# A node stage of a graph network: softmax denominators inverted once per head through DRAM, and columns kept tile by tile

## The edit

For turns 0 to 3 the denominators are inverted as before, on 128 partitions. For turns 4 to 24, one row per head (8 x 10,500) goes to DRAM when the stage begins, comes back on 112 partitions, is inverted in two halves of 375 columns, is written to DRAM, and is read turn by turn with each head's row on 16 partitions. Within the stage, `r_T` is written tile by tile by ScalarE; `n1`, `out2_T` and `sum2_T` follow in that order; TensorE then reads contiguous tiles. `hn_T` stays in node order, since it is stored, and GpSimd copies it into `hn_tiles` for the product with `w_src`; that copy stands in GpSimd's order behind `new_x` of the following turn.

```diff
+    AT_PLACE = 4
+    APART = N - AT_PLACE * TURN
+    COMPACT = 112
+    den_heads = dram("den_heads", (HEADS, APART))
+    inverse_heads = dram("inverse_heads", (HEADS, APART))
...
+    def tile_of(columns, s):
+        return columns[:, s * NT:(s + 1) * NT]
+    def in_node_order(columns):
+        return columns[:, 0:TURN].rearrange("c (s p) -> c p s", p=NT)
+    def node_order(columns):
+        return columns.rearrange("c (p s) -> c p s", s=WIDE)
...
 # sync engine
+                    sp.dma_start(den_heads, acc[0:HEADS, 1, AT_PLACE * TURN:N]).then_inc(den_out, 16)
                     fold(w_out_raw[:], t["L1_gnn_Wo"])
...
+                    sp.wait_ge(den_out, 16)
+                    sp.dma_start(compact[:], compact_rows(den_heads)).then_inc(den_back, 16)
+                    def load_inverse(n):
+                        wait(sp, conv_ready, n - 2)
+                        at = (n - AT_PLACE) * TURN
+                        source = bass.AP(inverse_heads.tensor, inverse_heads.offset + at, [[0, HD], [APART, HEADS], [1, TURN]])
+                        sp.dma_start(inverse[n % 3][:], source).then_inc(inverse_in[n % 3], 16)
                     for k in range(STEPS):
+                        if k == 1:
+                            sp.wait_ge(compact_inverted, 2)
+                            sp.dma_start(compact_rows(inverse_heads), compact[:]).then_inc(inverse_out, 16)
+                        if k == 2:
+                            sp.wait_ge(inverse_out, 16)
+                            load_inverse(AT_PLACE)
+                        if k >= 2 and AT_PLACE < k + 3 < TURNS:
+                            load_inverse(k + 3)
...
 # GpSimd
+                    def deal_h2(n):
+                        pool.wait_ge(hn_ready, n + 1)
+                        wait(pool, zs_ready, n - 1)
+                        nc.gpsimd.tensor_copy(in_node_order(hn_tiles[n % 2]), node_order(hn_T[n % 2][:])).then_inc(hn_dealt, 1)
                     shift_x(0)
-                    for n in range(TURNS):
-                        new_x(n)
+                    for n in range(TURNS + 1):
+                        if n < TURNS:
+                            new_x(n)
+                        if n:
+                            deal_h2(n - 1)
                         if n + 1 < TURNS:
                             shift_x(n + 1)
...
 # VectorE
                     def normalise(n):
-                        dve.wait_ge(inverted, n + 1)
+                        if n < AT_PLACE:
+                            dve.wait_ge(inverted, n + 1)
+                            by = acc[:, 1, cols(n)]
+                        else:
+                            dve.wait_ge(inverse_in[n % 3], 16 * len(range(n, AT_PLACE - 1, -3)))
+                            by = inverse[n % 3][:]
...
+                    def invert_compact(m):
+                        part = compact[:, m, :]
+                        dve.wait_ge(den_back, 16)
+                        nc.vector.tensor_scalar(part, part, EPS_SM, None, ALU.add).then_inc(compact_shifted, 1)
+                        dve.wait_ge(compact_shifted, m + 1)
+                        nc.vector.reciprocal(part, part).then_inc(compact_inverted, 1)
...
-                        if there(k + 2):
+                        if k + 2 < AT_PLACE:
                             invert(k + 2)
+                        if k < 2:
+                            invert_compact(k)
 # ScalarE
-                        nc.scalar.activation(r_T[n % 2][:], r_T_ps, ACT.Identity, bias=b_res[:]).then_inc(r_ready, 1)
+                        nc.scalar.activation(in_node_order(r_T[n % 2]), node_order(r_T_ps), ACT.Identity, bias=b_res[:]).then_inc(r_ready, 1)
...
 # TensorE
                     def to_rows(to, columns):
-                            last = nc.tensor.transpose(to[:, s, :], of_tile(columns, s), ident)
+                            last = nc.tensor.transpose(to[:, s, :], tile_of(columns, s), ident)
...
-                        to_columns(back_ps, n1[n % 2]).then_inc(n1_turned, 1)
+                        to_columns(back_ps, n1[n % 2], tile_of).then_inc(n1_turned, 1)
...
-                        pe.wait_ge(hn_ready, n + 1)
+                        pe.wait_ge(hn_dealt, n + 1)
                         pe.wait_ge(hidden_ready, KF * min(n + 3, TURNS))
                         wait(pe, zs_copied, n)
-                            last = nc.tensor.matmul(zs_ps[:, s, :], of_tile(hn_T[n % 2], s), w_src[:], start=True, stop=True)
+                            last = nc.tensor.matmul(zs_ps[:, s, :], tile_of(hn_tiles[n % 2], s), w_src[:], start=True, stop=True)
```

More of the change, by code:

```diff
@@ L300, in build @@
     assert N % TURN == 0
+    AT_PLACE = 4
+    APART = N - AT_PLACE * TURN
+    COMPACT = 112
+    assert APART * HEADS % (2 * COMPACT) == 0
+    den_heads = dram("den_heads", (HEADS, APART))
+    inverse_heads = dram("inverse_heads", (HEADS, APART))
     def turn_rows(table, i):
@@ L1771, in nodes_fourth @@
             h_T, conv, r_T, out2_T = (buffers(n, b, C_IN, TURN) for n, b in (("h_T", 3), ("conv", 2), ("r_T", 2), ("out2_T", 2)))
-            sum2_T, hn_T = (buffers(n, 2, C_IN, TURN) for n in ("sum2_T", "hn_T"))
+            sum2_T, hn_T, hn_tiles = (buffers(n, 2, C_IN, TURN) for n in ("sum2_T", "hn_T", "hn_tiles"))
+            inverse = buffers("inverse", 3, C_IN, TURN)
+            compact = sbuf(ctx, "compact", [COMPACT, 2, APART * HEADS // COMPACT // 2])
             hidden = buffers("hidden", 2, P, KF, TURN)
@@ L1785, in nodes_fourth @@
             shifted, inverted = sem(ctx, "shifted"), sem(ctx, "inverted")
+            den_out, den_back, compact_shifted, compact_inverted, inverse_out = (
+                sem(ctx, n) for n in ("den_out", "den_back", "compact_shifted", "compact_inverted", "inverse_out"))
+            inverse_in = [sem(ctx, f"inverse_in{m}") for m in range(3)]
             h_in, x_in, x_stored = ([sem(ctx, f"{n}{m}") for m in range(3)] for n in ("h_in", "x_in", "x_stored"))
@@ L1788, in nodes_fourth @@
             (conv_ready, projected, r_ready, r_turned, n1_ready, n1_turned, out2_ready, ff1_ready, hidden_ready,
-             ff2_ready, sum2_ready, sum2_turned, xs_ready, x_shifted, xs_scaled, xn_ready, y_ready, y_turned, hn_ready,
+             ff2_ready, hn_dealt, sum2_ready, sum2_turned, xs_ready, x_shifted, xs_scaled, xn_ready, y_ready, y_turned, hn_ready,
              zs_ready, zs_copied) = (sem(ctx, n) for n in (
                  "conv_ready", "projected", "r_ready", "r_turned", "n1_ready", "n1_turned", "out2_ready",
-                 "ff1_ready", "hidden_ready", "ff2_ready", "sum2_ready", "sum2_turned", "xs_ready", "x_shifted",
+                 "ff1_ready", "hidden_ready", "ff2_ready", "hn_dealt", "sum2_ready", "sum2_turned", "xs_ready", "x_shifted",
                  "xs_scaled", "xn_ready", "y_ready", "y_turned", "hn_ready", "zs_ready", "zs_copied"))
@@ L1824, in _ @@
                         load_x(n)
-                    for k in range(STEPS):
+                    compact_rows = lambda ap: ap.rearrange("h n -> (h n)").rearrange("(p m n) -> p m n", p=COMPACT, m=2)
+                    sp.wait_ge(den_out, 16)
[5 more added lines that the diff above has]
+                        sp.dma_start(inverse[n % 3][:], source).then_inc(inverse_in[n % 3], 16)
+                    for k in range(STEPS):
+                        if k == 1:
[6 more added lines that the diff above has]
+                            load_inverse(k + 3)
                         if k + 3 < TURNS:
@@ L1878, in normalise @@
                     def normalise(n):
-                        dve.wait_ge(inverted, n + 1)
-                        wait(dve, projected, n - 1)
-                        nc.vector.tensor_tensor(conv[n % 2][:], acc[:, 0, cols(n)], acc[:, 1, cols(n)], ALU.mult).then_inc(conv_ready, 1)
+                        if n < AT_PLACE:
[4 more added lines that the diff above has]
+                            by = inverse[n % 3][:]
+                        wait(dve, projected, n - 1)
+                        nc.vector.tensor_tensor(conv[n % 2][:], acc[:, 0, cols(n)], by, ALU.mult).then_inc(conv_ready, 1)
+                    def invert_compact(m):
[4 more added lines that the diff above has]
+                        nc.vector.reciprocal(part, part).then_inc(compact_inverted, 1)
                     nc.vector.memset(eps[:], EPS_LN).then_inc(eps_set, 1)
@@ L1958, in copy_h2 @@
                         act.wait_ge(y_turned, n + 1)
-                        wait(act, zs_ready, n - 1)
+                        wait(act, hn_dealt, n - 1)
                         wait(act, h_stored[n % 2], 16 * (n // 2))
@@ L2016, in to_rows, with to_columns @@
                         for s in range(WIDE):
-                            last = nc.tensor.transpose(to[:, s, :], of_tile(columns, s), ident)
+                            last = nc.tensor.transpose(to[:, s, :], tile_of(columns, s), ident)
                         return last
-                    def to_columns(to, rows):
```

(7 more changed lines are left out.)

## The program it belongs to

```python
# end of the transformer convolution (8 heads of 16 features)
den = segment_sum(ex, dst, num_segments=n) + 1e-16
agg = segment_sum((ex / den[dst])[:, :, None] * v[src], dst, num_segments=n)
conv = agg.reshape(n, DM) + x @ Wskip + bskip
out1 = conv @ Wo + bo
out2 = layer_norm(out1 + x, g1, b1)
out3 = relu(out2 @ Wf1 + bf1) @ Wf2 + bf2
out4 = layer_norm(out3 + out2, g2, b2)
# around it
x = x + out4
h = maximum(_layernorm(x), 0.0)
# first product of the next layer, per source node
zs = h @ Wm[H:2 * H]
```

## Where the time went without the edit

| What | before |
|---|---|
| time, median of 3 runs | 11398.67 us (11397.16 to 11401.39) |
| span of the profiled execution | 13276.9 us |
| products of `conv` with `w_out`, 25 turns | from 7922.0 to 8231.7 us of the span |
| granted TensorE clock in the slice around 8100 us | 9 (90% or more) |
| idle time of TensorE, all 25 turns: ahead of turning `y`, turning `n1`, `w_src` | 5.4, 5.1, 4.0 us |
| VectorE: adding the epsilon, reciprocal, product into `conv`, each x25 | 9.8, 82.0, 30.9 us |
| GpSimd: shift of `x`, product by `gain2`, sum into `xn`, each x25 | 41.4, 31.7, 31.8 us |

### Profiler output for the unedited kernel

One profiled execution on the slowest core, in us unless ns is written; L12 is line 12 of the kernel. 1 busy time (PEld: TensorE's weight loads), 2 busy tenths in 40 slices (PEclk: granted clock), 3 DMA queues, 4 the chain that ended last, 5 costly groups with the idle time before them and its releaser, 6 DMA issues. The chain is left out here.

```text
span 13276.9 us, 156644 instructions
## 1 busy us (share of the span) xinstructions
PE 7572.6 (57%) x35154; PEld 5551.3 (42%) x35154; DVE 6568.7 (49%) x24798; ACT 5906.8 (44%) x15606; POOL 8115.5 (61%) x8534
## 2 busy tenths in 40 slices
PE   3343344433343336566667779677788865555555
PEld 3333333323333336566666665455555542222223
DVE  4555555545555555566666667333334353333333
ACT  3555555445555555444444446344444443333333
POOL 5666666566666664566666643666666646666665
PEclk8555555555555557899999989666766676666666
DMA  4111111121111114444444433222322331111112
GB/s 87 27 28 27 28 27 28 35 48 28 28 27 27 28 28 131 126 136 135 135 135 135 136 108 101 85 91 91 94 91 92 93 92 46 47 47 47 47 47 58
DMA packets 760296, 944.32 MB, mean 71 GB/s; under 512 B 265792, under 2 KB 549264, under 8 KB 744635
## 3 DMA queue, kind: packets, MB, share of 16 engines
q0 software_dynamic: 292336, 548.21, 17.0%
q1 hardware_dynamic: 467036, 386.09, 9.8%
HBM read 860.14 MB, written 88.72 MB: 71 GB/s over the span
## 5 line engine op out<-in xcount | busy, mean ns | idle before, releaser
L1247 POOL DMA_INDIRECT rows<-table,src_idx x3322 | 3135.9, 944 | 1728.0 <-issue 938.6
L1443 PE MATMUL window<-hot,rows 128*66 128x128 f32 x6656 | 1675.3, 425 | 1419.6 <-ACT hot L1418 714.7
L1247 POOL DMA_INDIRECT rows<-kv_rows,src_idx x1661 | 1570.1, 945 | 996.3 <-issue 392.4
L1247 POOL DMA_INDIRECT rows<-zs_rows,src_idx x1661 | 1567.1, 943 | 840.9 <-issue 475.2
L1247 POOL DMA_INDIRECT rows<-h_rows,src_idx x1661 | 1567.0, 943 | 816.7 <-issue 488.1
L1443 PEld LDWEIGHTS window<-hot,rows 128*66 128x66 f32 x6656 | 1288.0, 225 | 1569.0 <-ACT hot L1418 774.2
L1418 ACT ACTIVATE hot<-hot,weight,minus 128x128 f32<-128x128 f32 x3328 | 1369.8, 482 | 802.0 <-DVE rescale L1385 397.6
L1348 DVE SCALAR_TENSOR_TENSOR acc<-acc,rescale,window 66x128 f32 x3328 | 1130.7, 340 | 1150.9 <-remote 875.7
L1326 DVE SCALAR_TENSOR_TENSOR picked<-iota_ps,local,acc 128x128 f32<-128x128 f32 x3328 | 1138.5, 342 | 481.5 <-issue 418.0
L2480 PE MATMUL window<-hot,rows 128*128 128x128 f32 x3328 | 725.6, 346 | 1018.9 <-issue 878.7
L2450 DVE TENSOR_TENSOR acc<-acc,window 128x128 f32 x1664 | 479.2, 288 | 1616.1 <-remote 1304.8
(11 more groups left out here) (229 smaller groups left out, 14557.2 us busy)
## 6 DMA issues: line engine op xcount, KB each, us to landing
q_win<-q_rows SPq DMA_DIRECT2D x1664, 64.0 KB
start<-start_row SPq DMA_DIRECT2D x104, 1024.0 KB
rows<-table,src_idx POOLq DMA_INDIRECT x3322
rows<-kv_rows,src_idx POOLq DMA_INDIRECT x1661
rows<-zs_rows,src_idx POOLq DMA_INDIRECT x1661
rows<-h_rows,src_idx POOLq DMA_INDIRECT x1661
seg_start<-start_row SPq DMA_DIRECT2D x208, 64.0 KB
acc<-dst_row SPq DMA_DIRECT2D x10, 1250.0 KB, 6.0
```

The source lines that it names most:

```text
L1247: pool.indirect_dma_start(out=self.rows[slot][:, k, :], out_offset=None, in_=table[:, :], in_offset=bass.IndirectOffsetOnAxis(ap=src_idx[: ...
L1443: last = nc.tensor.matmul(window[0:ROW1, j, k % QUAD, :], gathers.of(g - 1)[:, k, :], hot[j][:, k % QUAD, :], start=True, stop=True)
```

## Forecast, written ahead of the run

TensorE was taken to bound the stage: 3.2 - 1.3 - 0.1 = 1.8 us more a turn, times 24 is 43 us, plus 2 us for start and tail, gave 11444 us. The range was 11402 to 11478 in 8 of 10 cases.

## On the chip

New time over old: 1.0081, so slower.

The changed kernel took 11491.83 us, median of 4 runs (11486.02 to 11497.72), beside 11399.23 us (11397.16 to 11401.39): ratio 1.0081, 95% interval 1.0069 to 1.0093. It is slower by 92.6 us, about twice the forecast loss, and outside the stated range.

The account below looks back on a forecast made before the run.

Parts of the forecast that it names:

- Removing the inversions brings little, since VectorE is not what TensorE waits for: Stage turns: the removed inversions, 3.28 us a turn on VectorE, return little because TensorE does not wait for VectorE.
- The product with `w_src` begins about 3.2 us later, and the delay returns every turn: Stage loop: `w_src` waits for GpSimd's copy, some 1.2 us, behind the following turn's `new_x`; about 3.2 us later every turn.
- 1.8 us more a turn, that is 3.2 less 1.3 saved in `w_src` and `sum2` and 0.1 ahead of `xs`: Each stage turn: 3.2 us delay, less 1.3 in `w_src` and `sum2`, less 0.1 from earlier `xs`; `r`'s saving vanishes.
- the 43 that were forecast for 24 turns: Stage turns: 1.8 us more a turn, times 24, is 43 us.
- the sum: Stage: 3.2 - 1.3 - 0.1 = 1.8 us a turn, times 24 is 43 us, and 2 us for start and tail.
- 2 us for the trip's start and the tail: Trip's start and the tail: 2 us added to the 43 us of the turns.
- Should the copy not hold TensorE, 1.7 us a turn would be saved: Strongest opposing case, stage turns: full 1.7 us saved over 25 turns, 42 us, 11356 us in all; no separate chance given.
- the forecast 45: Whole kernel: the forecast loss, made of 43 us over 24 turns and 2 us for the trip's start and tail.

## Afterwards

### Why the prediction was wrong

The kernel became 92.6 us slower. The main cause was foreseen and is shown: GpSimd's copy of `hn_T` stands behind `new_x` of the following turn (GpSimd's two operations on `xs` and `xn`), and TensorE waits 2.95 us a turn for it. With the copy put ahead of `new_x`, the kernel took 11415.8 us instead of 11491.8 us, a turn 12.16 us instead of a mean of 15.7 us. Without the copy it took 11390.4 us, beside 11398.9 of the kernel before. What the forecast left out are two further costs of the same copy, each over 20 us.

- *Removing the inversions brings little, since VectorE is not what TensorE waits for*: right. With the compact inversion alone put into the kernel before, a turn stayed at 12.92 us, and the kernel took 11407.1 us beside 11398.9, not told apart from it.
- *The product with `w_src` begins about 3.2 us later, and the delay returns every turn*: right. From the end of `xs` on ScalarE (6914.12) to the product (6918.39) pass 4.27 us; before, it was 8110.89 to 8111.90, 1.01 us. That is 3.26 us more.
- *1.8 us more a turn, that is 3.2 less 1.3 saved in `w_src` and `sum2` and 0.1 ahead of `xs`*: right only at full clock, where a turn takes 14.64 us against 12.92, 1.72 us more. There the delay of 3.26 us is lessened by 1.21 us from the start of `w_src` to the turning of `n1` (1.41 us against 2.62), and by 0.32 from there to the end of `xs` (8.97 against 9.29). Over the first-to-last `conv` and the tail, the stage grew by 53.1 + 9.2 = 62.3 us. Take out what 12 slowed turns cost, 313.5 us for 20 turns less 20 x 14.64 = 20.7 us, and 41.6 us are left, beside the 43 that were forecast for 24 turns.
- *The first failed step: the sum took TensorE's durations at the clock of the kernel before, and held no term for a fall of the clock behind the new wait.* Behind the wait the granted clock fell to 0.54 in one stretch of 3 us, the lower level of 1.2 GHz for most of it, and that turn took 16.31 us instead of 14.64. Over whole turns it was 0.90 in 12 of 20 and 1.00 in the other 8: 20.7 us. With the wait cut to 0.33 us the clock stayed at 1.00, and so it did with a wait of 1.22 us, where a product by 1.0 ahead of `new_x` stood in for the copy. The Trainium skill, "TensorE: Matmul & The Clock Gate", section "HAM oscillation — how this bites in real kernels", describes a loop whose waits for transfers throttle the clock in every iteration; the trace agrees for 12 turns, here with a wait for another engine, and shows 8 that kept the clock with the same wait.
- *The second failed step: the sum held nothing for the rest of the program.* The 25 copies left a mark on two later phases: gathers at 952 ns in place of 944, 24.9 us over 2 x 1661 of them. It vanished both without the copy and with a product by 1.0 in its place; by what way the copies do it stays open.
- *2 us for the trip's start and the tail*: mis-sized. The start alone cost 4.6 us: TensorE waited 10.8 us for the weights instead of 6.2, behind the transfer of the denominators. The tail's 9.2 us, from the last `conv` to the first gather, comes from the copy too (without it the tail took 45.7 us in place of 56.2) and is counted above.
- *Should the copy not hold TensorE, 1.7 us a turn would be saved*: too much. With the copy ahead of `new_x` and a wait of 0.33 us, a turn took 12.16 us, 0.76 less than before; at full clock TensorE was busy 11.53 us of a turn of the changed kernel against 12.92, 1.39 us less.

In sum 41.6 + 20.7 + 24.9 + 4.6 + 1.0 (the two short stretches between and behind the later phases) = 92.8 us from the beginning of the stage on, beside a measured 92.6 for the whole; that the two lie this close is chance, as the traces differ by 2.4 us ahead of the stage already. The two terms that were not in the sum, clock and gathers, are 45.6 us: with them the forecast 45 would have been twice as large, which is what happened.

### What to carry to other kernels

Before putting an operation on an idle engine, ask what stands ahead of it in that engine's order and when that becomes ready: here GpSimd was idle two thirds of the turn, yet the copy began 2.25 us later than its input was there, and swapping two calls gave back 76 us. Price a new wait of the bounding engine at its clock behind the wait, not only at its length. And look at the phases behind the change as well: a small shift in an operation that runs 3322 times on the path, 8 ns here, was more than a quarter of the loss.

### What the runs showed of the hardware that was not expected

- 25 GpSimd copies of 128 x 500 raised every later gather of GpSimd from 944 to 952 ns, to the end of the program; 25 products by 1.0 with the same operands did not, nor did one small copy or one wide copy. Why is open.
- For the same rearrangement GpSimd took 1.05 us with the copy and 1.92 us with the product. The copy took 1.49 us behind `new_x`, where it begins while VectorE forms `conv` from two tiles; the last four copies of the same stage, with no `conv` beside them, took 1.03 to 1.04 us. The Trainium skill, "GPSIMD Engine Reference", section "Specifications", says that GpSimd shares its way to the memory with VectorE, with contention for VectorE instructions of two inputs there; the trace agrees for the copy, and for `conv`, which takes 0.67 us in the first three turns of the changed kernel, where GpSimd stands still, and 1.30 us where GpSimd works beside it. It does not hold for the product: `conv` took 0.67 us in a turn in which the product by 1.0 was running on GpSimd when it began.
- The same wait of 2.95 us let TensorE's clock fall in 9 turns and not in 8 others; three waits of 3.2 us let it fall each time, and steady waits of 1.22 us and of 0.33 us in two other kernels never did. What decides between the turns is open.
